# A two-layer gated cross-attention kernel: new order of work at its beginning and at the ends of both attentions

## Chip, cores and metric

The kernel runs on one core of a Trainium2 chip. The metric is device time in microseconds (us) of one execution. TensorE multiplies 128-row matrices and writes PSUM, ScalarE and VectorE evacuate PSUM, GpSimd works on SBUF alone, and SyncE issues all DMAs from one queue.

## What is computed

Four sequences of 256 rows and 512 features (`x`), each with 64 context rows (`ctx`). Two layers, each a cross-attention and a gated FFN, added to `x` with a scalar gate:

```
x = x + tanh(g_xattn[0]) * attn0(layernorm(x), ctx)    # K, V from ctx and x; 32 heads of 128, 4 KV heads
x = x + tanh(g_ffn[0])   * ffn0(layernorm(x))          # silu(x Wg ag) * (x Wu au), Wd, ad; 1376 wide
x = x + tanh(g_xattn[1]) * attn1(layernorm(x), ctx, mask)  # K, V from ctx alone, RMS-normed q and k; 8 KV heads
x = x + tanh(g_ffn[1])   * ffn1(layernorm(x))          # 1792 wide
```

All inputs and the output are fp32, but for the weights of `ffn1`, which are fp16.

## The kernel before

**Precision.** A product of two fp32 operands is three matmuls: each operand is split in a high part (ScalarE copies to fp32r) and a low part (VectorE or GpSimd subtracts the high part), and high*high, high*low and low*high are accumulated (two matmuls with the fp16 weights of the second FFN). So each intermediate has an evacuation on ScalarE (`ac_...`) followed by one on VectorE (`ve_...`), and each loaded weight has `split_hi` on ScalarE (L702) and `split_lo` on GpSimd (L986).

**Queues.** Each engine executes its own list in written order; semaphores carry what one waits for of another (`wait_ge`). The order on every engine is written by hand, function by function: `pe_...`, `ac_...`, `ve_...`, `po_...`. Matrices are streamed through a ring of four stage buffers by SyncE.

**Beginning.** SyncE loads x tiles 0 and 1, the weights of K and V of the first head group, the context, x tiles 2 to 7, and the stages. Layer norm of batch b (two tiles of 128 rows): VectorE takes statistics (`ve_ln_stats`, L395 to L400), GpSimd raises the variance to the power -0.5 (`po_ln`, L405), VectorE normalizes (`ve_ln_norm`, L413), TensorE transposes (`pe_ln`, L420), ScalarE and VectorE split (`ac_ln` L426, `ve_ln_lo` L432). `pe_attn0` computes K and transposed V of context (n=2), of the first (n=0) and of the second two sequences (n=1), then Q of blocks 0 to 3 and the scores of units 0 and 1, and enters the loop.

**Attention 0.** A unit is one batch with two heads; a head group has 16 units, `pe_unit0` runs unit i and the scores of unit i+2 and the Q of block i+4. A unit transposes its probabilities in three steps (`pe_pT`, L536), after GpSimd has doubled the context part (`po_dup`, L1005), multiplies with V (`pe_pv`) and with Wo (`pe_wo`, L563), and VectorE adds to x (`ve_add0`, L882). The last four units of the last group stand in `pe_tail0`, `ac_tail0`, `ve_tail0` and `po_tail0`, where the layer norm of batches 0 and 1 for the FFN is woven in. `pe_ffn` then computes gate and up of block 0 (`pe_gu`), the output products of unit 15 (`pe_tail0_ffn`), gate and up of block 1, and the first down product (`pe_down`, L1087), which needs all additions of attention 0.

**Attention 1.** A unit is one batch with four heads, eight units in a turn of the loop, `pe_unit1`. Its scores (`pe_s1`, L1332) lie two units ahead and its Q three; GpSimd scales the logits by the RMS of q (`po_rms`, `po_log_rms`), adds the mask, subtracts the maximum that VectorE finds and multiplies the exps by the reciprocal sum (`po_norm1`); `pe_p1T` (L1347) transposes, `pe_vw` (L1363) computes V Wo, and `pe_o1` (L1374) the output. The last turn is unrolled with `last=True`. In units 6 and 7 it has the layer norm of batches 0 and 1. The FFN follows only after all additions.

## Time and profile before

| | us |
|---|---|
| median of three runs | 1586.78 |
| lowest, highest | 1585.9, 1587.21 |
| the profiled execution | 1584.82 |
| its span in the profile | 1583.0 |
| TensorE busy in it | 1530.9 |
| VectorE, ScalarE, GpSimd busy | 1052.2, 802.1, 514.6 |

Times in the rows are us from the start of the span. Matmuls are pipelined: the busy time of one covers its fill and its drain, so the cost of one in a row of many is the distance between two starts. The granted clock is 1.00 at 2.4 GHz and 0.50 at 1.2 GHz.

### The profile page before, as it was taken

The page shows a single profiled execution, that of the slowest core. Times are in us where ns is not written, and L with a number is a line of the kernel's source. Part 1 is how long each engine was busy: PE and PEld are TensorE (multiplying, and loading weights), DVE is VectorE, ACT ScalarE, POOL GpSimd, SP SyncE. Part 2 cuts the span into 40 slices and gives each one's busy share as a digit, 9 for nine tenths or more (in the row PEclk, how much of TensorE's full clock was granted, in tenths as well). Part 3 has the DMA queues.
Part 4 walks back from the last instruction along what each step waited for, and adds up shares of the span by engine and source line. Part 5 has one row for each costly group of instructions (what it writes and reads, how often), then busy time and mean ns, then how long its engine had stood idle before and what let it go on. Part 6 is the DMA issues. An engine that isn't in the chain of part 4 may idle for free.

```text
span 1583.0 us, 24806 instructions
## 1 busy us (share of the span) xinstructions
PE 1530.9 (97%) x8472; PEld 1310.2 (83%) x8472; DVE 1052.2 (66%) x2286; ACT 802.1 (51%) x1602; POOL 514.6 (33%) x373
## 2 busy tenths in 40 slices
PE   6999999999999999999899999999999999979998
PEld 5788887888788888888688787899999999957887
DVE  5677667776677676877741525888888888864232
ACT  4455455554455545555343334656666666535443
POOL 3111111111112111111244445667766776530000
PEclk9999999999999999999999999999999999989999
DMA  6000100000000000000022334011111211002222
GB/s 195 1 28 28 41 28 16 28 32 23 30 27 28 14 15 27 28 21 14 27 89 91 97 99 137 28 55 54 53 40 40 66 40 28 11 14 70 70 70 87
DMA packets 102492, 74.60 MB, mean 47 GB/s; under 512 B 33904, under 2 KB 89200, under 8 KB 102384
## 3 DMA queue, kind: packets, MB, share of 16 engines
q1 hardware_dynamic: 102384, 73.23, 15.6%
q8 instruction: 59, 0.97, 0.2%
q14 instruction: 49, 0.40, 0.1%
HBM read 71.12 MB, written 2.10 MB: 46 GB/s over the span
## 4 chain that ended last, share of the span: by engine, by line
PE 66%; issue 22%; DVE 6%; POOL 5%; ACT 1%; DMA 0%; SPq 0%; POOLq 0%; DVEq 0%; ACTq 0%
PE bank_a L453 14%; PE bank_s L453 11%; PE bank_t L1374 6%; PE bank_b L453 5%; PE bank_t L1087 5%; PE bank_s L1332 3%; PE bank_s L495 3%; PE bank_b L563 3%; PE bank_t L1363 2%; PE bank_t L563 2%; PE bank_t L536 2%; PE bank_t L453 2%; PE bank_b L1087 2%; POOL wq_lo L986 1%; POOL wo_lo L986 1%
## 5 line engine op out<-in xcount | busy, mean ns | idle before, releaser
L1005 POOL TENSOR_TENSOR prob<-prob,ones 128x256 f32<-128x256 f32 x64 | 39.2, 613 | 618.0 <-ACT prob L726 618.0
L726 ACT ACTIVATE prob<-bank_s,nmax 128x320 f32<-128x320 f32 x256 | 132.7, 523 | 131.1 <-DVE nmax L854 131.1
L453 PE MATMUL bank_a<-xT_hi,wq_hi 128*128 128x512 f32 (+1 forms) x512 | 179.6, 351 | 1.1 <-DVE qT_lo L864 1.1
L453 PE MATMUL bank_a<-xT_lo,wq_hi 128*128 128x512 f32 (+1 forms) x512 | 173.6, 339 | 0.0
L453 PE MATMUL bank_a<-xT_hi,wq_lo 128*128 128x512 f32 (+1 forms) x512 | 173.2, 338 | 0.0
L772 ACT ACTIVATE pT_hi<-bank_t 128x512 fp32r<-128x512 f32 x188 | 106.0, 597 | 106.1 <-PE bank_t L536 101.2
L854 DVE TENSOR_REDUCE nmax<-bank_s 128x1 f32<-128x320 f32 x256 | 115.7, 486 | 32.2 <-PE bank_s L495 32.2
L453 PE MATMUL bank_s<-xT_lo,gu_hi 128*128 128x512 f32 x300 | 118.7, 396 | 0.0
L453 PE MATMUL bank_s<-xT_hi,gu_hi 128*128 128x512 f32 x300 | 118.7, 396 | 0.0
L882 DVE SCALAR_TENSOR_TENSOR x_sb<-bank_b,gain,x_sb 128x512 f32<-128x512 f32 x128 | 95.2, 743 | 24.5 <-PE bank_b L563 24.4
L536 PEld LDWEIGHTS bank_t<-ident,prob 128*128 128x128 f32 x752 | 89.8, 141 | 24.8 <-issue 6.8
L536 PE MATMUL bank_t<-ident,prob 128*128 128x128 f32 x752 | 104.8, 275 | 5.6 <-issue 4.8
L453 PEld LDWEIGHTS bank_a<-xT_hi,wq_lo 128*128 128x128 f32 x512 | 96.9, 189 | 12.0
L453 PEld LDWEIGHTS bank_a<-xT_lo,wq_hi 128*128 128x128 f32 x512 | 96.5, 188 | 9.9
L453 PEld LDWEIGHTS bank_a<-xT_hi,wq_hi 128*128 128x128 f32 x512 | 96.6, 189 | 9.1 <-DVE qT_lo L864 1.6
L889 DVE TENSOR_TENSOR pT_lo<-bank_t,pT_hi 128x512 fp32r<-128x512 f32 x124 | 85.8, 692 | 24.0 <-ACT pT_hi L772 22.1
L882 DVE SCALAR_TENSOR_TENSOR x_sb<-bank_t,gain,x_sb 128x512 f32<-128x512 f32 x128 | 95.1, 743 | 0.5 <-PE bank_t L563 0.5
L897 DVE TENSOR_TENSOR oT_lo<-bank_s,oT_hi 128x512 fp32r<-128x512 f32 x62 | 42.9, 692 | 73.3 <-ACT oT_hi L776 73.3
L1672 DVE TENSOR_TENSOR vw_lo<-bank_t,vw_hi 64x512 fp32r<-64x512 f32 x128 | 87.6, 684 | 2.0
L1144 ACT ACTIVATE h_hi<-h 128x512 fp32r<-128x512 f32 x50 | 31.6, 632 | 112.4 <-DVE h L1183 60.3
L986 POOL TENSOR_TENSOR gu_lo<-stage,gu_hi 128x1024 fp32r<-128x1024 f32 x22 | 52.7, 2396 | 106.4 <-ACT gu_hi L1121 106.4
L1483 ACT ACTIVATE vw_hi<-bank_t 64x512 fp32r<-64x512 f32 x128 | 75.7, 591 | 12.2 <-PE bank_t L1363 9.8
(279 smaller groups left out, 4618.8 us busy)
## 6 DMA issues: line engine op xcount, KB each, us to landing
stage<-in_wq SPq DMA_DIRECT2D x16, 512.0 KB, 3.7
stage<-in_wo SPq DMA_DIRECT2D x16, 512.0 KB, 3.7
stage<-in_wq1T SPq DMA_DIRECT2D x16, 512.0 KB, 3.6
stage<-in_wo1T SPq DMA_DIRECT2D x16, 512.0 KB, 3.7
stage<-in_wg0T SPq DMA_DIRECT2D x22, 256.0 KB, 3.0
stage<-in_wu0T SPq DMA_DIRECT2D x22, 256.0 KB, 3.4
stage<-in_wd0T SPq DMA_DIRECT2D x22, 256.0 KB, 3.4
stage<-in_wg1T SPq DMA_DIRECT2D x28, 128.0 KB, 2.3
```

The lines of the kernel that those rows point to most:

```text
L453: mm = pe.matmul(out_ap, a(c), b(c), start=first and c == chunks[0] and n == 0, stop=last and c == chunks[-1] and n == len(passes) - 1)
L536: mm = pe.transpose(pT_bank_of(i, step, last)[:, j * P:(j + 1) * P], pT_chunk(i, j, c), ident[:, :])
L563: mm = pe.matmul(wo_bank[c][:, :], o[:, q0:q0 + P], w[:, par, hh, :], start=n == 0, stop=n == 2)
L726: ac.activation(prob[:, i % 2, j, 0:KVL0], bank_s[j % 2][:, 0:KVL0], ACT.Exp, bias=nmax[:, j:j + 1], accum_out=rsum[:, i % 2, j:j + 1]).th ...
L772: ac.activation(pT_hi[:, PT_ORDER[step], :], pT_bank_of(i, step, last)[:, :], ACT.Copy).then_inc(a_thi, 1)
L854: ve.tensor_reduce(nmax[:, j:j + 1], bank_s[j % 2][:, 0:KVL0], AX_X, ALU.max, negate=True).then_inc(a_max, 1)
L882: ve.scalar_tensor_tensor(out=x_sb[:, t, :], in0=wo_bank[c][:, :], scalar=gain[:, i % 2, j:j + 1], in1=x_sb[:, t, :], op0=ALU.mult, op1=AL ...
L889: ve.tensor_tensor(pT_lo[:, c, :], bank[:, :], f32(pT_hi[:, c, :]), ALU.subtract).then_inc(a_tlo, 1)
L986: po.tensor_tensor(dst, src, f32(hi), ALU.subtract).then_inc(done, 1)
L1087: mm = pe.matmul(ffn_acc[q][:, :], t[h][:, par, q * P:(q + 1) * P], t[w][:, par, :], start=f == 0 and k == 0, stop=f == nf - 1 and k == le ...
L1374: mm = pe.matmul(o1_bank[:, :], p[:, hp, c * P:(c + 1) * P], w[:, i // 2 % 2, i % 2, hp, :], start=hp == 0 and k == 0, stop=hp == 1 and k ...
L1672: ve.tensor_tensor(vw_lo[rows, a, b, c, :], w1_bank[rows, :], f32(vw_hi[rows, a, b, c, :]), ALU.subtract).then_inc(b_wlo, 1)
```

## The change

**Beginning.** The context is loaded first, then x of batch 0, the weights of K, of V (a semaphore for each), x of batch 1, the first stage, the rest. Context and weights are split in halves. TensorE first runs 48 transposes of the identity. The normalization moves from VectorE to ScalarE (`ac_ln_norm`: scale and bias), and GpSimd computes its bias (`po_ln_start`: add, multiply by -1, power, multiply). Q of blocks 0 and 1 and the scores of units 0 and 1 stand ahead of K and V of the second half, Q alternates between two banks, and `pe_k_hi_first` runs the products with the high part of x ahead of those with the low part.

**End of attention 0.** ScalarE's evacuations of transposed probabilities stand ahead of two exps; statistics, variance and additions are in a new order on VectorE; the normalization is on ScalarE with its bias from GpSimd (`po_ln_bias`). Gate and up of FFN blocks 0 and 1 are computed in column halves (`pe_gu_half`: the columns of x tiles 0 and 1, then those of 2 and 3; 256 columns a matmul where `pe_gu` has 512), with unit 15's output products and the transposes of batch 1 between them.

**End of attention 1.** Units 4 to 7 have an order of their own (`pe_tail1` and its fellows, with a second buffer pair for the transposed probabilities), the same gate and up halves between the products of units 6 and 7, and unit 7's output product (`pe_tail1_last`) behind them. The FFN's banks are chosen anew for this.

The core of the diff, added lines alone except in `po_tail0` (the lines that they replace are in the functions above; eight leading spaces are cut):

```diff
...
 def _(sp):
...
+    def load_x(t):
...
+    def load_stream(n):
...
+    sp.dma_start(prob[:, 0, :, 0:BATCH * CTX], ctxT.rearrange("(c p) n -> p c n", p=P)).then_inc(s_ctx, 16)
+    for t in range(TB):
+        load_x(t)
+    sp.dma_start(kv_stage[:, 0, :, :], k_rows(wk0, 0, HD)).then_inc(s_wk0, 16)
+    sp.dma_start(kv_stage[:, 1, :, :], k_rows(wv0, 0, HD)).then_inc(s_kvst, 16)
+    for t in range(TB, 2 * TB):
+        load_x(t)
+    load_stream(0)
+    for t in range(2 * TB, NT):
+        load_x(t)
+    for n in range(1, RING):
+        load_stream(n)
...
+def ve_ln_moments(ve, b):
+    for t in (2 * b, 2 * b + 1):
+        ve_ln_sums(ve, t, lambda t: x_after[0](ve, t))
+    for t in (2 * b, 2 * b + 1):
+        ve.wait_ge(l_stats, t + 1)
+        ve.bn_aggr(ln_mv[:, t, :], ln_stats[:, t, :]).then_inc(l_mv, 1)
+def po_ln_start(po, b):
+    po.wait_ge(l_mv, 2 * b + 2)
+    po.tensor_tensor(ln_var[:, 2 * b:2 * b + 2], ln_mv[:, 2 * b:2 * b + 2, 1], eps[:, 0:2],
+                     ALU.add).then_inc(l_var, 1)
+    po_ln_bias(po, 0, b, b + 1)
+def po_ln_bias(po, k, b, nmean_done):
+    po.wait_ge(l_var, BATCH * k + b + 1)
+    po.tensor_tensor(ln_bias[:, 2 * b:2 * b + 2], ln_mv[:, 2 * b:2 * b + 2, 0], neg_one[:, 0:2],
+                     ALU.mult).then_inc(l_nmean, 1)
+    po_ln(po, k, b)
+    po.wait_ge(l_nmean, nmean_done)
+    po.wait_ge(l_rstd, BATCH * k + b + 1)
+    po.tensor_tensor(ln_bias[:, 2 * b:2 * b + 2], ln_bias[:, 2 * b:2 * b + 2], ln_rstd[:, 2 * b:2 * b + 2],
+                     ALU.mult).then_inc(l_bias, 1)
+def ac_ln_norm(ac, k, b, bias_done):
+    ac.wait_ge(l_bias, bias_done)
+    if BATCH * k + b >= 2:
+        ac.wait_ge(l_tr, NT * k + 2 * b - 2)
+    if b > 0:
+        ac.wait_ge(l_xn, NT * k + 2 * b)
+    for t in (2 * b, 2 * b + 1):
+        ac.activation(ln_out[:, t % 4, :], x_sb[:, t, :], ACT.Identity, bias=ln_bias[:, t:t + 1],
+                      scale=ln_rstd[:, t:t + 1]).then_inc(l_xn, 1)
 def ve_ln_norm(ve, k, b):
...
+    for step in range(3):
+        pe_pT(pe, g, 15, step, True)
...
+    pe.wait_ge(a_tlo, 3 * KV0 * UNITS0 - 2)
+    pe_ln(pe, 1, 0, ln1_banks[0])
...
 def pe_tail0_ffn(pe, g):
+    pe.wait_ge(l_hi, NT + 2)
+    pe_gu_half(pe, 0, 0, 0, 0, NT + 2)
...
+    pe_gu_half(pe, 0, 1, 1, 0, NT + 2)
+    pe_ln(pe, 1, 1, ln1_banks[1])
...
+    pe.wait_ge(l_hi, NT + 4)
+    pe_gu_half(pe, 0, 0, 0, SEQ, NT + 4)
+    pe_gu_half(pe, 0, 1, 1, SEQ, NT + 4)
+WARM = 48
+def pe_k_hi_first(pe, bank, n, tiles):
+    rhs_hi, rhs_lo = kv_rhs(n)
+    pe.wait_ge(l_hi, tiles)
+    for c in range(KC):
+        for k, w in enumerate((wkv_hi, wkv_lo)):
+            pe.matmul(bank[:, :], w[:, 0, c, :], rhs_hi(c), start=c == 0 and k == 0, stop=False)
+    pe.wait_ge(l_lo, tiles)
+    for c in range(KC):
+        mm = pe.matmul(bank[:, :], wkv_hi[:, 0, c, :], rhs_lo(c), start=False, stop=c == KC - 1)
+    mm.then_inc(a_k, 1)
 def pe_attn0(pe):
+    for n in range(WARM):
+        pe.transpose(bank_a[:, 0:P], ident[:, :], ident[:, :])
...
+    pe.wait_ge(a_wk0_lo, 1)
+    pe.wait_ge(s_clo, 2)
...
+    pe.wait_ge(a_wkv_lo, 1)
...
+    pe_k_hi_first(pe, k_bank[0], 0, 4)
...
+        pe_q(pe, 0, 0, part, q_bank[0])
+    pe.wait_ge(a_vTc, 2)
+    pe_v(pe, v_bank[0], 0)
+    pe_v(pe, v_bank[1], 1)
...
+        pe_q(pe, 0, 1, part, q_bank[1], evacuated=1)
...
+    pe.wait_ge(a_klo, 1)
+    pe_ln(pe, 0, 2, ln0_banks[2])
+    pe.wait_ge(a_vlo, 2)
+    pe_ln(pe, 0, 3, ln0_banks[3])
...
+    pe_k_hi_first(pe, k_bank[1], 1, NT)
...
+    pe_vT(pe, vT_bank[1], 1)
+    pe.wait_ge(a_klo, 3)
+    for part in range(2):
+        pe_q(pe, 0, 2, part, q_bank[0], evacuated=1)
+    pe.wait_ge(a_vTc, 3)
+    pe_v(pe, v_bank[0], 2)
+    pe_v(pe, v_bank[1], 3)
+    pe.wait_ge(a_qlo, 2)
+    for part in range(2):
+        pe_q(pe, 0, 3, part, q_bank[1], evacuated=1)
...
+        for step in range(3):
+            ac_pT(ac, g, i + 1, step, True)
+        ac_exp(ac, g, i + 2, 2)
+        ac_exp(ac, g, i + 2, 3)
...
+    ac_ln_norm(ac, 1, 0, 5)
...
+    for step in range(3):
+        ac_pT(ac, g, 15, step, True)
+    ac_ln(ac, 1, 0, ln1_banks[0])
+    ac_gu(ac, 0, 1, 1, 0, 0)
...
+    ac_ln_norm(ac, 1, 1, 6)
+    ac_ln(ac, 1, 1, ln1_banks[1])
 def ac_attn0(ac):
...
 def ve_tail0(ve, g):
+    def x1(t):
+        x_after[1](ve, t)
...
+        if i == 13:
+            ve_ln_sums(ve, 0, x1)
+            ve_ln_sums(ve, 1, x1)
...
+        ve_gain(ve, g, i + 1)
...
+            ve_ln_var(ve, 1, 0)
...
+        if i == 12:
+            ve_add0(ve, g, i, 1, 1)
...
+    ve_add0(ve, g, 13, 1, 1)
...
+    ve_ln_lo(ve, 1, 0, ln1_banks[0])
...
+    ve_gain(ve, g, 15)
...
+    ve_ln_stats(ve, 1, 1, x1)
+    ve_add0(ve, g, 15, 0, 0)
+    ve_add0(ve, g, 15, 0, 1)
+    ve_ln_lo(ve, 1, 1, ln1_banks[1])
+    ve_add0(ve, g, 15, 1, 0)
+    ve_add0(ve, g, 15, 1, 1)
 def ve_attn0(ve):
...
 def po_tail0(po, g):
...
+    po_ln_bias(po, 1, 0, 5)
...
-    po_ln(po, 1, 0)
-    po_ln(po, 1, 1)
...
+    po_ln_bias(po, 1, 1, 6)
 def po_attn0(po):
...
+    for w, banks, done in ((0, ffn_g[n], s["gate"]), (1, ffn_u[n], s["up"])):
         def part(name):
...
+def pe_gu_half(pe, n, m, ms, c0, lo_done):
+    t, s = ffn_t[n], F[n]
+    pe.wait_ge(s["gu_lo" if n == 0 else "gu_hi"], m + 1)
+    pe.wait_ge(s["h"], m + 1)
+    cols = slice(c0, c0 + SEQ)
+    w_hi = ["gu_hi"] + ["gu_lo"] * (n == 0)
+    both = ((0, ffn_g[n][ms % 2], s["gate"]), (1, ffn_u[n][ms % 2], s["up"]))
+    for w, bank, _ in both:
+        for c in range(KC):
+            for k, name in enumerate(w_hi):
+                pe.matmul(bank[:, cols], t[name][:, ms % 2, w, c, :], xT_hi[:, c, cols],
+                          start=c == 0 and k == 0, stop=False)
+        if w == 0:
+            pe.wait_ge(l_lo, lo_done)
+    for w, bank, done in both:
+        for c in range(KC):
+            mm = pe.matmul(bank[:, cols], t["gu_hi"][:, ms % 2, w, c, :], xT_lo[:, c, cols],
+                           start=False, stop=c == KC - 1)
+        if c0:
+            mm.then_inc(done, 1)
 def pe_down(pe, n, m, ms):
...
+def pe_tail1(pe, jj):
+    pe_p1T(pe, jj, 4, True)
+    pe_s1(pe, jj, 6, 0)
+    pe_vw(pe, jj, 3, 0)
+    pe_q1(pe, jj, 7, 0)
+    pe_o1(pe, jj, 4, 0)
+    pe_s1(pe, jj, 6, 1)
+    pe_vw(pe, jj, 3, 1)
+    pe_q1(pe, jj, 7, 1)
+    pe_s1(pe, jj, 7, 0)
+    pe_p1T(pe, jj, 5, True)
+    pe_o1(pe, jj, 4, 1)
+    pe_vw(pe, jj, 3, 2)
+    pe_o1(pe, jj, 5, 0, p1T_odd)
+    pe_vw(pe, jj, 3, 3)
+    pe_o1(pe, jj, 5, 1, p1T_odd)
+    pe_s1(pe, jj, 7, 1)
+def pe_tail1_ffn(pe, jj):
+    pe.wait_ge(b_add, 2 * BATCH * KV1 - 1)
+    pe_ln(pe, 3, 0, ln3_banks[0])
+    pe_p1T(pe, jj, 6, True)
+    pe_o1(pe, jj, 6, 0)
+    pe.wait_ge(l_hi, 3 * NT + 2)
+    pe_gu_half(pe, 1, 0, 0, 0, 3 * NT + 2)
+    pe_o1(pe, jj, 6, 1)
+    pe.wait_ge(b_add, 2 * BATCH * KV1)
+    pe_gu_half(pe, 1, 1, 1, 0, 3 * NT + 2)
+    pe_ln(pe, 3, 1, ln3_banks[1])
+    pe_p1T(pe, jj, 7, True)
+    pe.wait_ge(l_hi, 3 * NT + 4)
+    pe_gu_half(pe, 1, 0, 0, SEQ, 3 * NT + 4)
+    pe_gu_half(pe, 1, 1, 1, SEQ, 3 * NT + 4)
+def pe_tail1_last(pe, jj):
+    for c in range(TB):
+        pe_o1(pe, jj, 7, c, p1T_odd)
+    pe.wait_ge(b_acc, 1 + 2 * BATCH * KV1)
 def pe_attn1(pe):
...
+def ac_tail1(ac, jj):
+    ac_p1T(ac, jj, 4)
+    ac_cross(ac, jj, 6, 0)
+    ac_vw(ac, jj, 3, 0)
+    ac_exp1(ac, jj, 5)
+    ac_q1(ac, jj, 7, 0)
+    ac_cross(ac, jj, 6, 1)
+    ac_vw(ac, jj, 3, 1)
+    ac_q1(ac, jj, 7, 1)
+    ac_cross(ac, jj, 7, 0)
+    ac_p1T(ac, jj, 5, p1T_odd)
+    ac_vw(ac, jj, 3, 2)
+    ac_exp1(ac, jj, 6)
+    ac_gu(ac, 1, 0, 0, 0, 0)
+    ac_ln_norm(ac, 3, 0, 7)
+    ac_vw(ac, jj, 3, 3)
+    ac_ln(ac, 3, 0, ln3_banks[0])
+    ac_cross(ac, jj, 7, 1)
+    ac_p1T(ac, jj, 6)
+    ac_gu(ac, 1, 1, 1, 0, 0)
+    ac_ln_norm(ac, 3, 1, 8)
+    ac_ln(ac, 3, 1, ln3_banks[1])
+    ac_exp1(ac, jj, 7)
+    ac_p1T(ac, jj, 7, p1T_odd)
 def ac_attn1(ac):
...
+def ve_tail1(ve, jj):
+    def x3(t):
+        x_after[3](ve, t)
+    ve_log_max(ve, jj, 5)
+    ve_p1T(ve, jj, 4)
+    ve_s1(ve, jj, 6, 0)
+    ve_rec1(ve, jj, 5)
+    ve_vw(ve, jj, 3, 0)
+    ve_q1(ve, jj, 7, 0)
+    ve_s1(ve, jj, 6, 1)
+    ve_add1(ve, jj, 4, 0)
+    ve_vw(ve, jj, 3, 1)
+    ve_q1(ve, jj, 7, 1)
+    ve_ln_sums(ve, 0, x3)
+    ve_p1T(ve, jj, 5, p1T_odd)
+    ve_add1(ve, jj, 4, 1)
+    ve_log_max(ve, jj, 6)
+    ve_ln_sums(ve, 1, x3)
+    ve_ln_var(ve, 3, 0)
+    ve_vw(ve, jj, 3, 2)
+    ve_add1(ve, jj, 5, 0)
+    ve.wait_ge(b_var, nth(jj, 7))
+    ve_s1(ve, jj, 7, 0)
+    ve_rec1(ve, jj, 6)
+    ve_vw(ve, jj, 3, 3)
+    ve_add1(ve, jj, 5, 1)
+    ve_ln_lo(ve, 3, 0, ln3_banks[0])
+    ve_p1T(ve, jj, 6)
+    ve_s1(ve, jj, 7, 1)
+    ve_ln_stats(ve, 3, 1, x3)
+    ve_add1(ve, jj, 6, 0)
+    ve_log_max(ve, jj, 7)
+    ve_add1(ve, jj, 6, 1)
+    ve_rec1(ve, jj, 7)
+    ve_ln_lo(ve, 3, 1, ln3_banks[1])
+    ve_p1T(ve, jj, 7, p1T_odd)
+def ve_tail1_last(ve, jj):
+    for c in range(TB):
+        ve_add1(ve, jj, 7, c)
 def ve_attn1(ve):
...
+def po_tail1(po, jj):
+    po_log_sub(po, jj, 5)
+    po_norm1(po, jj, 5)
+    po_rms(po, jj, 6)
+    po_log_rms(po, jj, 6)
+    po_log_mask(po, jj, 6)
+    po_log_sub(po, jj, 6)
+    po_ln_bias(po, 3, 0, 7)
+    po_norm1(po, jj, 6)
+    po_rms(po, jj, 7)
+    po_ln_bias(po, 3, 1, 8)
+    po_log_rms(po, jj, 7)
+    po_log_mask(po, jj, 7)
+    po_log_sub(po, jj, 7)
+    po_norm1(po, jj, 7)
 def po_attn1(po):
...
+    ac.sem_inc(s_kvst, 16)
...
+    for c in (0, 2):
+        split_hi(ac, cT_hi[:, c:c + 2, :], prob[:, 0, c:c + 2, 0:BATCH * CTX], s_chi)
+    ac_wkv_first(ac)
+    ac_ln_norm(ac, 0, 0, 1)
...
+    ac_ln_norm(ac, 0, 1, 2)
+    ac_k(ac, 0, 0, k_bank[2], 2)
...
+    ac_ln_norm(ac, 0, 2, 3)
+    ac_k(ac, 0, 1, k_bank[0], 0)
+    ac_ln_norm(ac, 0, 3, 4)
+    ac_vT(ac, 0, 1, vT_bank[0], 0)
...
+    ac_q(ac, 0, 0, q_bank[0])
+    ac_v(ac, 0, 0, v_bank[0])
+    ac_v(ac, 0, 1, v_bank[1])
+    ac_q(ac, 0, 1, q_bank[1])
+    ac_exp(ac, 0, 0, 0)
+    ac_exp(ac, 0, 0, 1)
+    ac_ln(ac, 0, 2, ln0_banks[2])
+    ac_ln(ac, 0, 3, ln0_banks[3])
+    ac_exp(ac, 0, 0, 2)
+    ac_exp(ac, 0, 0, 3)
+    ac_exp(ac, 0, 1, 0)
+    ac_exp(ac, 0, 1, 1)
...
+    ac_k(ac, 0, 2, k_bank[1], 1)
+    ac_exp(ac, 0, 1, 2)
+    ac_exp(ac, 0, 1, 3)
...
+    ac_q(ac, 0, 2, q_bank[0])
+    ac_v(ac, 0, 2, v_bank[0])
+    ac_v(ac, 0, 3, v_bank[1])
+    ac_q(ac, 0, 3, q_bank[1])
...
+    ac_ffn(ac, 1, lambda eng: eng.wait_ge(b_wlo, 4 * BATCH * KV1))
...
 def _(ve):
...
+    ve_ln_moments(ve, 0)
+    ve_ln_moments(ve, 1)
...
+    ve_k(ve, 0, 0, k_bank[2], 2)
...
+    ve_ln_moments(ve, 2)
+    ve_ln_moments(ve, 3)
...
+    ve_q(ve, 0, 0, q_bank[0])
+    ve_v(ve, 0, 0, v_bank[0])
+    ve_v(ve, 0, 1, v_bank[1])
+    ve_q(ve, 0, 1, q_bank[1])
+    ve_max(ve, 0, 0, 0)
+    ve_max(ve, 0, 0, 1)
+    ve_ln_lo(ve, 0, 2, ln0_banks[2])
+    ve_max(ve, 0, 0, 2)
+    ve_max(ve, 0, 0, 3)
+    ve_ln_lo(ve, 0, 3, ln0_banks[3])
+    ve_max(ve, 0, 1, 0)
+    ve_max(ve, 0, 1, 1)
+    ve_k(ve, 0, 2, k_bank[1], 1)
+    ve_max(ve, 0, 1, 2)
+    ve_max(ve, 0, 1, 3)
...
```

## Rows read from the trace of the kernel before

**Rows 1.** The page, its first line of busy times and the granted clock in 40 slices (tenths).

```profile
PE 1530.9 (97%) x8472; PEld 1310.2 (83%) x8472; DVE 1052.2 (66%) x2286; ACT 802.1 (51%) x1602; POOL 514.6 (33%) x373
...
PEclk9999999999999999999999999999999999989999
```

**Rows 2.** Timeline of TensorE, 0 to 60 us: start, us, engine, line, operation, [idle before <- releaser].

```profile
12.67 0.55 PE L453 MATMUL bank_s<-cT_hi,wkv_hi 128*128 128x256 f32 x1 [3.03 <-POOL cT_lo L986]
...
15.37 1.26 PE L420 MATMUL bank_s<-ident,ln_out 128*128 128x128 f32 x8
16.38 0.36 PE L453 MATMUL bank_b<-cT_hi,wkv_hi 128*128 128x256 f32 x1
...
18.20 0.50 PE L453 MATMUL bank_a<-xT_hi,wkv_hi 128*128 128x512 f32 x1
...
21.10 1.04 PE L420 MATMUL bank_t<-ident,ln_out 128*128 128x128 f32 x8
...
27.38 0.49 PE L453 MATMUL bank_s<-xT_hi,wkv_hi 128*128 128x512 f32 x1 [1.57 <-DVE xT_lo L432]
...
54.22 1.03 PE L536 MATMUL bank_t<-ident,prob 128*128 128x128 f32 x8
```

**Rows 3.** Timeline of TensorE at the end of attention 0.

```profile
765.12 0.51 PE L547 MATMUL bank_a<-pT_hi,v_hi 128*128 128x512 f32 x1 [0.93 <-ACT pT_hi L772]
...
771.58 0.80 PE L563 MATMUL bank_b<-wo_hi,oT_hi 128*128 128x512 f32 x1 [4.10 <-DVE oT_lo L897]
...
774.31 1.91 PE L420 MATMUL bank_s<-ident,ln_out 128*128 128x128 f32 x8
...
796.72 0.40 PE L1087 MATMUL bank_t<-wd_hi,h_hi 128*128 128x512 f32 x1
```

**Rows 4.** Windows: stretch, length, busy PE, PEld, DVE, ACT, POOL, granted clock, DMA share, GB/s.

```profile
425.00:430.00 5.00, 2.69 (x15) 2.09 (x13) 3.01 (x6) 1.51 (x5) 0.61 (x1) 0.88 0.04 11
430.00:435.00 5.00, 5.00 (x23) 4.08 (x22) 2.39 (x5) 1.79 (x3) 0.00 (x0) 0.78 0.03 7
768.00:772.00 4.00, 0.42 (x1) 0.42 (x2) 3.96 (x11) 0.17 (x1) 1.39 (x2) 0.77 0.00 0
772.00:776.00 4.00, 4.00 (x14) 3.34 (x14) 2.63 (x4) 0.60 (x1) 0.00 (x0) 0.50 0.00 0
1400.00:1405.00 5.00, 4.08 (x13) 3.40 (x14) 1.86 (x4) 0.26 (x1) 1.71 (x2) 0.50 0.01 3
```

**Rows 5.** Timeline of TensorE at the end of attention 1.

```profile
1374.69 0.60 PE L1347 MATMUL bank_t<-ident,prob1n 128*128 128x128 f32 x4
...
1400.92 0.80 PE L1374 MATMUL bank_t<-vw_hi,p1T_hi 128*128 128x512 f32 x1 [4.77 <-DVE p1T_lo L1637]
...
1408.15 0.55 PE L1374 MATMUL bank_t<-vw_hi,p1T_hi 128*128 128x512 f32 x1 [2.78 <-DVE x_sb L1678]
...
1426.70 0.39 PE L1087 MATMUL bank_t<-wd_hi,h_hi 128*128 128x512 f32 x1
```

**Rows 6.** The page, DMA issues: KB each, median us from issue to landing.

```profile
stage<-in_wq SPq DMA_DIRECT2D x16, 512.0 KB, 3.7
```

**Rows 7.** Timeline of all engines, 0 to 50 us; lines of ScalarE and GpSimd.

```profile
6.26 0.71 POOL L405 TENSOR_TENSOR ln_rstd<-ln_var,neg_half 128x2 f32<-128x2 f32 x1 [4.70 <-DVE ln_var L400]
...
7.76 2.47 POOL L986 TENSOR_TENSOR wkv_lo<-kv_stage,wkv_hi 128x1024 fp32r<-128x1024 f32 x1 [0.78 <-ACT wkv_hi L702]
...
8.90 1.06 ACT L702 ACTIVATE cT_hi<-prob 128x1024 fp32r<-128x1024 f32 x1 [1.22 <-DMA prob<-in_ctxT]
...
22.22 2.41 POOL L986 TENSOR_TENSOR wq_lo<-stage,wq_hi 128x1024 fp32r<-128x1024 f32 x1 [1.12 <-DVE ln_out L413]
...
49.21 0.61 POOL L1005 TENSOR_TENSOR prob<-prob,ones 128x256 f32<-128x256 f32 x1 [18.80 <-ACT prob L726]
```

**Rows 8.** The page, costliest groups: count, busy us, mean ns, idle before.

```profile
L772 ACT ACTIVATE pT_hi<-bank_t 128x512 fp32r<-128x512 f32 x188 | 106.0, 597 | 106.1 <-PE bank_t L536 101.2
...
L889 DVE TENSOR_TENSOR pT_lo<-bank_t,pT_hi 128x512 fp32r<-128x512 f32 x124 | 85.8, 692 | 24.0 <-ACT pT_hi L772 22.1
```

268 lines of the change are left out of this document (91 added, 177 removed).

## The prediction, made before the changed kernel had run

> **What bounds the kernel now.** I read the page first: TensorE is busy for 97% of the span, and its granted clock is full in all slices but one [rows 1]. So only time in which TensorE waits, or runs at the half level, can be won. I then listed TensorE's instructions in order of time where the page's slices show less than nine tenths, and asked for the idle time ahead of each. Three stretches stand out, and they are the three that the change rewrites.
>
> The beginning: TensorE starts real work at 12.67 us, behind the GpSimd subtraction that makes the low part of the context, and reaches the loop at 54.22 [rows 2]. The first twelve matmuls of 256 columns take 2.70 us (12.67 to 15.37); the same twelve a little later fit into 1.82 (16.38 to 18.20, with a wait of 0.28 in it; 0.12 each). The array runs at half rate until about 16. From 12.67 to 54.22 are 41.55 us; the work at full rate, 33.2, is eight projections of twelve 512-column matmuls at 2.87 (18.20 to 21.10), two context ones at 1.44, three times eight transposes at 0.8 (21.10, less the last one's tail), 1.4 for V and 3.5 for eight scores. The rest is waiting (the 1.57 us ahead of 27.38 is one of six) and the cold array.
>
> The end of attention 0: between the last P V product (765.12) and the output product at 771.58 TensorE waits 4.10 us for VectorE, whose queue holds the statistics of four tiles ahead of the subtraction that TensorE needs; 774.31 shows eight transposes at 1.91 us, against 1.04 at 21.10 [rows 2, 3]. The windows name the reason: granted clock 0.77, then 0.50 after that gap [rows 4], the lower level of 1.2 GHz. The end of attention 1 has three such gaps (4.77, 2.78 and a third of 2.2) because score, softmax, transpose and output product of the last two units follow each other with nothing between, and again the clock is 0.50 in 1400 to 1405 [rows 4, 5].
>
> **Part 1, the beginning.** The context is issued first instead of fifth. A 512 KB load with the queue to itself lands after 3.7 us [rows 6]; here it shares with x, whose first tiles, the weights of K and V, x of batch 1, wq and then the rest follow it in that order on the one queue, so I take 4.8 (bounds 4.4 and 8.90, where ScalarE got it before [rows 7]). ScalarE splits it in two halves and GpSimd follows: 2.47 us per 1024 columns [rows 7], so the low part is complete at 7.8. Behind it GpSimd's queue holds the normalization of batch 0: add, negate, power, multiply. The power costs 0.71 [rows 7]; the three others are in no row. Bounds: nothing, and 0.71. I take 0.2, because a multiply of 128x256 costs only 0.61 [rows 7]. With handovers that is 1.5, so 9.3. ScalarE normalizes two tiles (0.6 each, as its evacuations of the same size [rows 8]), TensorE transposes, and K of the context starts at 11.1 while GpSimd has finished its half of the weights (1.24) at 10.5. That is 1.6 earlier, and at full rate it takes 1.44 instead of 2.70 if the 48 transposes ahead of it have lifted the clock. If a third of them run at 0.21 and the rest at 0.1 (an eighth of 1.91 and of 1.04, less a tail of 0.2), they end at about 8.3, ahead of the first real one at 10.1.
>
> Then the waits of the new order. (a) Tiles 2 and 3 wait for x, statistics and again 1.5 us of GpSimd: transposed by 14.3, a wait of 1.0. K and V of the first half then run to 21.4. (b) On ScalarE the normalization of batch 2 stands ahead of the copy of K. It waits for GpSimd, which first takes wq (2.41 us [rows 7]; its high part is ready at 17.45), then the four small operations: 21.4. The copy of K ends at 23.1, its low part at 23.8, and TensorE, which now waits for K ahead of the first Q, stands 2.4 us. (c) Scores of unit 1 need the exps of unit 0, whose maxima stand on VectorE behind the low part of batch 2: 2.3 us. (d) The first Q of the loop waits for block 3, projected last: 0.5. So 11.1 + 33.2 + 1.0 + 2.4 + 2.3 + 0.1 for joins gives the loop at 50.1, and 0.5 for (d). Against 54.22: **3.6 us gained**; 6.2 of waits come back in new places.
>
> **Part 2, the end of attention 0.** Evacuations of the transposed probabilities move ahead of two exps on ScalarE and behind nothing new on VectorE, so the 0.93 us ahead of 765.12 and its like one unit earlier go, with a short handover each: 2.9 us by the last P V. The statistics leave VectorE's critical stretch, but GpSimd now takes the normalization of batch 0 (negate, power, multiply: 1.3 us, from 764.1) ahead of the copy of unit 15's probabilities (0.61), so TensorE, free at 764.0, waits till 766.2. ScalarE also has that normalization ahead of unit 14's output: its high part ends at 767.2, low at 767.9 (0.692 [rows 8]); TensorE's transposes fill 1.2 of it and 0.5 is idle. So 4.10 becomes 2.2 + 0.5. Output product, transposes, P V: 773.4. Then gate and up of blocks 0 and 1 in four halves: 96 matmuls of 256 columns at 0.12 (11.5 us) for 48 of 512 at 0.233 (11.2), 0.3 dearer. In return the first halves need only tiles 0 and 1, and unit 15's products and the last transposes lie between. Gate and up end at 788.6. Silu's table load, `h` and its low part end at 788.2, just ahead of that. The down product starts at 788.6 instead of 796.72 [rows 3]: **8.1 us gained**, counted with a full clock in the new version.
>
> **Part 3, the end of attention 1.** Without a wait, TensorE's work from 1374.69 to the down product is 34.3 us (eight output products of six matmuls at 1.39, two Q projections at 2.88, four V Wo products at 0.7, four halves of scores at 0.96, 64 matmuls of gate and up at 0.12, 3.0 of transposes): the new order could start it at 1409, against 1426.70 [rows 5]. Queues in their written order take back: the fourth V Wo product waits for VectorE's low part of the third (1.7, to 1392.4); unit 6's output product for ScalarE's copy of its probabilities, behind two normalizations and two copies (2.5); its second half 0.4; the transposes of unit 7 for the long chain of it, which waits for GpSimd's power over eight columns behind the normalization of batch 1, mask, maximum, exp (3.5); the last output product stands on VectorE behind `h` (1.0), and the down product, whose third bank it shares, waits for the last addition (0.9). Sum 10.0 with 0.7 of joins: 1419.7. **7.0 us gained**, again at full clock.
>
> **The clock.** Gaps of 2 us have pulled it down here: in 425 to 430 TensorE is busy for 2.69 of 5 us and 0.88 is granted [rows 4]. The new version keeps gaps of 2.2 (end 0), 2.5 and 3.5 (end 1). With the next window (0.78) that is 3.4 us at the lower level (0.12 and 0.22 of 5 us, over a half). Each end may keep one such stretch, of which half is lost, 1.7. Bounds for both together: nothing, and what the rows show of before, 5.8 us at the lower level in 768 to 776 and 5.0 in 1400 to 1405, which cost half, 5.4. I take 3.4. The warm transposes are the other clock item, below.
>
> **The sum.** 3.6 + 8.1 + 7.0 = 18.7, less 3.4 for the clock: 15.3. The profiled execution took 1584.82 (span 1583.0 and 1.8 around it) and goes to 1569.5; the median of the runs shown, 1586.78, lies 2.0 above it, so the forecast for the median is **1571.5**.
>
> **Rivals.**
> A, the clock stays full in both ends, since their gaps are now cut up by work: 18.7 gained, 1568.1. For: the 1.57 gap at 27.38 left the array fast. Against: the 2.3 gap in 425 to 430. Chance 0.15.
>
> B, the 48 transposes don't bring the array up. The trace has no row of transposes alone for long; the eight at 15.37 run between slow matmuls and those of 16.38 are fast. If none of them counts, they cost 0.21 each, last from 1.6 to 11.7, and stand ahead of the real ones in TensorE's queue: K of the context starts at 13.4, at half rate, and batch 1 is transposed 2.9 us later than in the sum. Forecast 1574.4. Chance 0.15. The Trainium skill (TensorE: Matmul & The Clock Gate, Part 4: PE-mode transpose) says that transposes do not count as activity that lifts the clock. By that rule this rival is the case.
>
> C, GpSimd's small operations cost as much as its power (0.7): three more in each of three serial normalizations, 1.5 more each at the beginning (4 us, as the second hides part), 1.0 at the end of attention 0 and 0.5 in the last: 5.5 lost, 1577. For: the only small one seen costs 0.71. Against: 0.61 for 128 times as many columns. Chance 0.12.
>
> D, the waits only change places: VectorE and GpSimd run their queues in written order with handovers that I sum at little, and each of the three gains shrinks to what the clock takes back, within 3 us of before: 1586. For: every end has DVE or GpSimd queued with little slack. Against: the 4.10, 4.77 and 2.78 are bare waits, twice as long as what replaces them. Chance 0.08.
>
> E, slower: the array falls back to half rate in the whole beginning. Place: from K of the context to the loop. The new beginning keeps gaps of 1.0, 2.4 and 2.3. Price: each us of full-rate work at half rate costs one us; all 33.2 of it would cost 33, time 1601. It decides from 15.3 + 3 = 18 us of such work on. Against: gaps of 1.57 among it cost nothing before. Chance 0.06.
>
> **How the numbers follow.** Forecast 0.44, A 0.15, B 0.15, C 0.12, D 0.08, E 0.06. Faster by over 0.2% (3.2 us, about what a measurement can tell from no change): 0.44 + 0.15 + 0.15 + 0.12 = 0.86. Same: 0.08. Slower: 0.06. The range leaves D and E out (0.14). Its low end is A with small operations on GpSimd at nothing (3 us): 1565. Its high end takes C with the clock's cost of before (5.4 for 3.4) and a context that lands two us later than taken: 1581.
>
> **What would show it.** K of the context at 11.1 and at 0.12 a matmul (B: 0.225, after 13); the first GpSimd add near 0.2 us (C: 0.7); a wait of TensorE for K's low part near 21 to 24; the loop's first transposes near 50; GpSimd's copy of unit 15 behind its normalization, and unit 14's output product at 767.9 less the 3.6 of the beginning, against 771.58; the two down products 11.7 and 18.7 us earlier than 796.72 and 1426.70; at most one stretch at 0.50 in each end. The prediction is wrong if the loop bodies, FFNs or the start of attention 1 change their lengths, or if the clock costs in the ends what it did.

## Result and profile after

| us | before | after |
|---|---|---|
| median | 1586.34 (4 runs) | 1563.12 (4 runs) |
| lowest, highest | 1584.58, 1587.21 | 1561.84, 1564.35 |
| ratio after/before, 95% interval | | 0.9854, 0.9841 to 0.9866 |
| profiled execution, its span | 1584.82, 1583.0 | 1564.35, 1561.4 |

The change gains 23.2 us. The forecast was 1571.5, with a range of 1565 to 1581: the direction was right, the size was not, and the time lies 1.9 us below the low end of the range. The page looks as before [rows 1]: TensorE 98% busy in place of 97%.

```profile
PE 1522.5 (98%) x8600; PEld 1320.9 (85%) x8600; DVE 1039.9 (67%) x2266; ACT 814.0 (52%) x1620; POOL 518.8 (33%) x397
...
PEclk9999999999999999999999999999999999989999
```

The timeline of TensorE in the beginning of the changed kernel (start, us, engine, line, operation, idle time before it and its releaser), which answers to [rows 2]:

```profile
1.68 8.00 PE L736 MATMUL bank_a<-ident 128*128 128x128 f32 x48 [1.68 <-POOL ident L2085]
10.44 1.36 PE L477 MATMUL bank_t<-ident,ln_out 128*128 128x128 f32 x8 [0.77 <-ACT ln_out L462]
11.56 0.36 PE L510 MATMUL bank_s<-cT_hi,wkv_hi 128*128 128x256 f32 x1
11.76 0.28 PE L510 MATMUL bank_s<-cT_lo,wkv_hi 128*128 128x256 f32 x1
11.88 0.28 PE L510 MATMUL bank_s<-cT_hi,wkv_lo 128*128 128x256 f32 x1
...
24.89 0.50 PE L510 MATMUL bank_a<-xT_hi,wq_hi 128*128 128x512 f32 x1 [2.81 <-DVE k_lo L946]
...
37.23 0.38 PE L555 MATMUL bank_s<-k_hi,qT_hi 128*128 128x320 f32 x1 [2.24 <-ACT prob L810]
```

K of the context starts at 11.56 (forecast 11.1) and its matmuls are 0.12 apart: full rate. The loop's first transposes start at 52.28, against 54.22, where 50.1 and 0.5 of wait were forecast. The end of attention 0, which answers to [rows 3]:

```profile
761.91 1.09 PE L596 MATMUL bank_t<-ident,prob 128*128 128x128 f32 x8 [1.72 <-POOL prob L1081]
764.10 0.50 PE L623 MATMUL bank_b<-wo_hi,oT_hi 128*128 128x512 f32 x1 [0.66 <-DVE oT_lo L974]
784.82 0.40 PE L1184 MATMUL bank_t<-wd_hi,h_hi 128*128 128x512 f32 x1
```

The 4.10 us are 1.72 + 0.66 (forecast 2.2 + 0.5), and the down product stands 11.9 us earlier than 796.72, where the two forecast terms make 11.7. The end of attention 1, which answers to [rows 5]:

```profile
1384.73 0.50 PE L1472 MATMUL bank_t<-vw_hi,p1T_hi 128*128 128x512 f32 x1 [2.06 <-DVE p1T_lo L1796]
1397.32 1.11 PE L1445 MATMUL bank_t<-ident,prob1n 128*128 128x128 f32 x4 [3.34 <-POOL prob1n L1999]
1406.54 0.50 PE L1472 MATMUL bank_t<-vw_hi,wk_hi 128*128 128x512 f32 x1 [0.84 <-DVE x_sb L1837]
1409.05 0.50 PE L1184 MATMUL bank_t<-wd_hi,h_hi 128*128 128x512 f32 x1 [0.84 <-DVE x_sb L1837]
```

Here too the waits are the forecast ones (2.5, 3.5, 1.0, 0.9 were named; the 1.7 ahead of the fourth V Wo product came as 1.34). The windows (stretch, length, busy PE, PEld, DVE, ACT, POOL, granted clock, DMA share, GB/s), which answer to [rows 4]:

```profile
34.00:39.00 5.00, 2.76 (x13) 2.47 (x14) 3.91 (x8) 3.72 (x11) 0.00 (x0) 0.86 0.01 2
235.00:240.00 5.00, 2.80 (x15) 2.19 (x14) 2.96 (x6) 1.51 (x5) 0.61 (x1) 0.90 0.04 11
...
1385.00:1390.00 5.00, 5.00 (x24) 4.57 (x24) 3.27 (x14) 1.05 (x2) 3.65 (x6) 0.66 0.24 56
...
1395.00:1400.00 5.00, 2.69 (x13) 2.69 (x14) 2.73 (x5) 1.70 (x4) 1.04 (x1) 0.61 0.00 0
1400.00:1405.00 5.00, 5.00 (x29) 4.87 (x29) 1.38 (x2) 3.88 (x6) 0.00 (x0) 0.70 0.10 26
```

One per microsecond, these windows show the lower clock in stretches of which each costs 1.7 us (the sum of one less the granted clock). The kernel before has seven, at 429 us, two at 770 to 777 and four between 1398 and 1419. The changed kernel has six up to TensorE's last work, two of them new: after the wait of 2.24 us in the beginning, and at the first return of attention 0's loop. Three are in the end of attention 1, none in the end of attention 0.

Comparing the starts of the same products in both traces gives the surprise. P V of unit 0 stands 1.6 us earlier, that of unit 61 3.9, the down product of FFN 0 11.9, the start of attention 1 14.3, the same at its last units 14.4, the down product of FFN 1 17.65, the last one 21.6. So the three rewritten stretches brought 1.6 + 8.0 + 3.2 = 12.8, and **8.8 us came from code in which nothing was changed**: the loop of attention 0 and both FFNs. The form rows of the FFN's gate and up products (count | busy us, mean ns) say where; first before, then after:

```profile
L453 PE MATMUL bank_s<-xT_lo,gu_hi 128*128 128x512 f32 x300 | 118.7, 396 | 0.0
```

```profile
L510 PE MATMUL bank_s<-xT_lo,gu_hi 128*128 128x512 f32 x224 | 87.2, 389 | 0.0
```

The same matmul is 7 ns shorter. What the change does to it can only be indirect: it declares three small tiles (`ln_bias`, `neg_one`, `eps`) ahead of all weight buffers, which move up by 96 bytes per partition, from byte 108320 to 108416, while `xT_hi` and `xT_lo` (32896 and 49280) stay.

### The profile page after: what moved, and what is told of

The parts are those of the page before. It is cut to its first block, busy times and chain, and to the rows that moved or that the text cites. A ratio compares the mean times of both kernels' runs of the same rounds, so it can differ in the third digit from the quotient of the medians.

```text
span 1561.4 us, 25099 instructions
## 1 busy us (share of the span) xinstructions
PE 1522.5 (98%) x8600; PEld 1320.9 (85%) x8600; DVE 1039.9 (67%) x2266; ACT 814.0 (52%) x1620; POOL 518.8 (33%) x397
## 4 chain that ended last, share of the span: by engine, by line
PE 89%; DVE 5%; POOL 2%; issue 2%; ACT 2%; DMA 0%; SPq 0%; DVEq 0%; ACTq 0%; POOLq 0%
PE bank_a L510 19%; PE bank_s L510 8%; PE bank_b L510 7%; PE bank_s L555 7%; PE bank_t L1472 5%; PE bank_t L596 5%; PE bank_b L623 5%; PE bank_t L623 5%; PE bank_t L1184 5%; PE bank_t L510 4%; PE bank_s L1427 3%; PE bank_t L1461 2%; PE bank_s L610 2%; PE bank_s L607 2%; PE bank_s L608 2%
## 5 line engine op out<-in xcount | busy, mean ns | idle before, releaser
L510 PE MATMUL bank_a<-xT_hi,wq_hi 128*128 128x256 f32 (+1 forms) x504 | 175.4, 348 | 3.4 <-DVE k_lo L946 2.8
L510 PE MATMUL bank_a<-xT_hi,wq_lo 128*128 128x256 f32 (+1 forms) x504 | 170.3, 338 | 0.0
L510 PE MATMUL bank_a<-xT_lo,wq_hi 128*128 128x256 f32 (+1 forms) x504 | 169.9, 337 | 0.0
L510 PE MATMUL bank_s<-xT_hi,gu_hi 128*128 128x512 f32 x224 | 87.2, 389 | 0.0
L510 PE MATMUL bank_s<-xT_lo,gu_hi 128*128 128x512 f32 x224 | 87.2, 389 | 0.0
L1054 POOL TENSOR_TENSOR wq_lo<-stage,wq_hi 128x1024 fp32r<-128x1024 f32 x32 | 77.3, 2417 | 19.2 <-ACT wq_hi L786 19.2
```

Of the source, the lines that this page charges most:

```text
L510: mm = pe.matmul(out_ap, a(c), b(c), start=first and c == chunks[0] and n == 0, stop=last and c == chunks[-1] and n == len(passes) - 1)
L1054: po.tensor_tensor(dst, src, f32(hi), ALU.subtract).then_inc(done, 1)
```

## Experiments

In each, "transposes" or "fillers" are 128x128 transposes of the identity whose result nobody reads; in the diffs a filler's count stands as a number where the kernel has it in a tuple. The half-clock stretches are counted in windows of 1 us of the profiled execution. "Faster" and "slower" are against the changed kernel's 1563.12 where nothing else is named. The 95% interval of each ratio reaches 1.7 to 2.7 us to either side, so a difference of under 3 us between two of these kernels is not clear by the times alone.

### 1. Do the addresses do it? (e1 to e4)

```diff
+        spacer = sb(ctx, "spacer", [P, 24])   # e1: 96 bytes, in the kernel before
         wq_hi = sb(r0, "wq_hi", [P, 2, KC, 2 * HD], F32R)
```

> The kernel before, with 96 unused bytes per partition allocated ahead of the weight buffers, so that wq, wkv, gu0, gu1 and all that is allocated behind them lie 96 bytes higher, at the addresses that they have in the changed kernel (byte 108416 in place of 108320); xT_hi and xT_lo stay where they were. No instruction is changed. The theory of the addresses (products of 512 columns with xT as moving operand go at 0.229 in place of 0.2333 us because the weights now start at a multiple of 64 bytes): about 8.8 us faster, 1577.5, with the FFN steps 0.21 and 0.15 us shorter. The rival (the FFN's new choice of PSUM banks, the place of the code, or what other engines do): as before, 1586.3.

Measured: 1574.16, ratio to before 0.9928 (0.9914 to 0.9941). The kernel before becomes 11.5 us faster without a changed instruction.

```profile
L454 PE MATMUL bank_s<-xT_lo,gu_hi 128*128 128x512 f32 x300 | 116.8, 389 | 0.0
```

The opposite, 160 bytes more in the changed kernel:

```diff
+        spacer = sb(ctx, "spacer", [P, 40])
         wq_hi = sb(r0, "wq_hi", [P, 2, KC, 2 * HD], F32R)
```

> The changed kernel, with 160 unused bytes per partition ahead of the weight buffers, so that they start at byte 108576, which is the address of before (108320) plus 256, and no multiple of 64. The theory of the addresses: the 8.8 us go, about 1572, and the 512-column products are back at 0.2333. The rival: nothing changes, 1563.

Measured: 1571.06, 0.9911 (0.9896 to 0.9926); the matmuls are back.

```profile
L511 PE MATMUL bank_s<-xT_lo,gu_hi 128*128 128x512 f32 x224 | 88.6, 395 | 0.0
```

Two more shifts of the kernel before, for the rule, 32 and 64 bytes:

```diff
+        spacer = sb(ctx, "spacer", [P, 8])     # e3; [P, 16] in e4
         wq_hi = sb(r0, "wq_hi", [P, 2, KC, 2 * HD], F32R)
```

> The kernel before with 32 unused bytes ahead of the weight buffers: they start at 108352, a multiple of 64 but not of 128. If a multiple of 64 is what counts: 1577.5, as with 96 bytes. If only a multiple of 128 does, or the distance of 96 itself: 1586.3. The rival that addresses do nothing: 1586.3 as well.

Measured: 1575.84, 0.9940 (0.9927 to 0.9954).

> The kernel before with 64 unused bytes ahead of the weight buffers: they start at 108384, 32 bytes past a multiple of 64, as before. If the multiple of 64 counts: 1586.3, no gain. If any shift against the old place helps: below 1580.

Measured: 1581.19, 0.9970 (0.9959 to 0.9982). So the addresses are the cause of the gain in untouched code, and the rule that I had (a multiple of 64 bytes) is wrong: 64 bytes more also help a little. The shift is worth 11.5 us in the kernel before (e1) and 7.9 in the changed one (e2). The work itself differs alike in both pairs; but e2's profile has four stretches of half clock where the changed kernel's has six, and the mean granted clock of its four executions is 0.995 to 0.997, against 0.992 to 0.994.

### 2. Each part undone (e5 to e8)

All four keep the addresses of the changed kernel. In e5 to e7 the functions of one part are those of before on all engines.

```diff
-            for n in range(WARM):
-                pe.transpose(bank_a[:, 0:P], ident[:, :], ident[:, :])
             pe_ln(pe, 0, 0, ln0_banks[0])
-            pe.wait_ge(a_wk0_lo, 1)
-            pe.wait_ge(s_clo, 2)
+            pe.wait_ge(a_wkv_lo, 1)
+            pe.wait_ge(s_clo, 1)
             pe_k(pe, k_bank[2], 2)
...
-            for t in range(TB):
-                load_x(t)
+            for t in range(TB):
+                sp.dma_start(x_sb[:, t, :], x_rows[t]).then_inc(s_x[t], 16)
+            load_kv(sp, 0)
```

> The changed kernel with the beginning of before (loads in the old order, no transposes ahead, LayerNorm 0 normalised on the vector engine, the old orders of all five engines up to the loop of attention 0); both ends and all addresses stay those of the changed kernel. My theory: the beginning is worth what the prediction said of it, 3.6 us, or the 1.6 that the first P.V product shows between the two traces; the runs of before with shifted addresses reach their first P.V product at 57.9 to 58.7 in place of 57.30, so I expect 3: 1566. The rival that the beginning carries the unexplained 8.8 us: 1572 or more.

Measured: 1562.70, 0.9855 (0.9838 to 0.9871), level with the changed kernel: **by these times the new beginning nets nothing**, although the changed kernel's trace is ahead at the first P V product (55.70 against 57.10). The undo is not a clean one: e5 also meets one stretch of half clock in the end of attention 1, where the changed kernel meets three (e14 below takes that difference out). The windows of e5 show what it does not have:

```profile
34.00:39.00 5.00, 3.78 (x23) 2.94 (x23) 1.62 (x3) 1.88 (x5) 0.00 (x0) 1.00 0.00 0
235.00:240.00 5.00, 3.29 (x19) 2.55 (x17) 3.82 (x8) 2.07 (x8) 0.61 (x1) 1.00 0.04 10
```

```diff
             pe_pv(pe, g, 14, True)
-            for step in range(3):
-                pe_pT(pe, g, 15, step, True)
+            pe_pT(pe, g, 15, 0, True)
             pe_wo(pe, g, 14, 0)
...
-            pe.wait_ge(l_hi, NT + 2)
-            pe_gu_half(pe, 0, 0, 0, 0, NT + 2)
+            pe.wait_ge(l_lo, NT + NT // 2)
+            pe_gu(pe, 0, 0, 0)
             pe_wo(pe, g, 15, 0)
```

> The changed kernel with the end of attention 0 and the entry into FFN 0 of before (all engines); beginning, end of attention 1 and addresses stay. The prediction's term of 8.1 us at full clock, which the traces bear out with 8.0: 1571. The rival that the waits only change places once the clock and the first FFN step are counted in: 1565 or less.

Measured: 1567.02, 0.9881 (0.9865 to 0.9898): 3.9 us slower, half of what was expected.

```profile
767.87 0.50 PE L623 MATMUL bank_b<-wo_hi,oT_hi 128*128 128x512 f32 x1 [4.10 <-DVE oT_lo L969]
...
792.13 0.39 PE L1173 MATMUL bank_t<-wd_hi,h_hi 128*128 128x512 f32 x1
```

The wait of 4.10 us is back, and the down product is 7.3 later than 784.82. But from the first to the last down product of FFN 0 e6 takes 173.1 us and the changed kernel 174.1 (a new wait of 0.80 us in its first step), and the rest up to FFN 1's down product 447.7 against 450.1, with two stretches of half clock fewer: 7.3 - 1.0 - 2.4 = 3.9. The edit leaves the order in attention 1 as it was, so the 2.4 hang on when the work arrives there; they can be chance as well.

```diff
-            for i in range(BATCH):
+            for i in range(UNITS1):
                 pe_unit1(pe, KV1 // 2 - 1, i, True)
-            pe_tail1(pe, KV1 // 2 - 1)
...
-        ffn_g = [(bank_s[0], bank_s[1]), (bank_a, bank_s[0])]
-        ffn_u = [(bank_o, bank_a), (bank_b, bank_s[1])]
+        ffn_g = [(bank_s[0], bank_s[1]), (bank_s[0], bank_s[1])]
+        ffn_u = [(bank_o, bank_a), (bank_o, bank_a)]
```

> The changed kernel with the end of attention 1, the entry into FFN 1 and FFN 1's PSUM banks of before; beginning, end of attention 0 and addresses stay. The prediction's term of 7.0 us less its share of the clock: 1569. The reading of the two traces (3.2 us gained up to the first down product, because the clock still drops in the new end): 1566.3. The rival that FFN 1's new banks carry the shorter FFN steps (0.15 us each, 4 us in all): 1570 and FFN 1 back at 152.0 us from its first to its last down product, in place of 148.1.

Measured: 1568.09, 0.9881 (0.9865 to 0.9898): 5.0 slower. FFN 1 takes 148.4 from its first to its last down product, where the changed kernel takes 148.1, so its new PSUM banks do next to nothing. The four executions of e7 lie between 1564.95 and 1570.72, so the 5.0 is a rough figure; the profiled one is the slowest, with a mean granted clock of 0.988 where the others have 0.992 to 0.994. In it, TensorE met the lower clock in the old end for 20 us:

```profile
1388.00:1393.00 5.00, 4.00 (x12) 3.31 (x13) 1.95 (x4) 0.18 (x1) 1.71 (x2) 0.50 0.00 0
1393.00:1398.00 5.00, 2.22 (x7) 1.53 (x7) 2.70 (x5) 1.53 (x3) 1.04 (x1) 0.50 0.00 0
1398.00:1403.00 5.00, 2.81 (x10) 1.92 (x9) 3.37 (x8) 1.54 (x2) 0.69 (x1) 0.50 0.01 2
1403.00:1408.00 5.00, 5.00 (x17) 4.21 (x16) 2.31 (x5) 1.19 (x2) 0.00 (x0) 0.50 0.23 54
```

```diff
-        WARM = 48
+        WARM = 0
```

> The changed kernel without the 48 transposes of the identity at its start. If they warm the array: the K product of the context (12 products of 256 columns at 11.56, now 0.12 us apart) goes at half rate, 0.23 apart, and with it the LayerNorm transposes and the first part of vT: 1.4 to 3 us slower, 1564.5 to 1566, unless part of it is taken up by the wait of 2.81 us for k_lo at 22 us. If transposes do not warm it: no change, 1563, with the K product as fast as before the edit.

Measured: 1566.13, 0.9874 (0.9858 to 0.9891), 3.0 slower. Without the transposes the same matmuls are 0.21 apart until about 14:

```profile
11.96 0.56 PE L510 MATMUL bank_s<-cT_hi,wkv_hi 128*128 128x256 f32 x1
12.32 0.41 PE L510 MATMUL bank_s<-cT_lo,wkv_hi 128*128 128x256 f32 x1
12.53 0.41 PE L510 MATMUL bank_s<-cT_hi,wkv_lo 128*128 128x256 f32 x1
```

The granted clock is 1.00 from 6.9 us on with the transposes and from 14.2 without. So 48 transposes, and nothing else before them, do bring the array to full rate. The Trainium skill (TensorE: Matmul & The Clock Gate, Part 4: PE-mode transpose) says that transposes don't count as activity that lifts the clock; for these fp32 ones the measurement decides against it. They end at 9.68 and TensorE then still waits 0.77 us for the first normalized tile, so they cost nothing.

### 3. Does idle time bring the lower clock? (e9, e10, e12)

```diff
             pe_vT(pe, vT_bank[0], 0)
+            pe_fill(pe, bank_s[0], 20)
             pe.wait_ge(a_klo, 2)
...
             pe_scores(pe, 0, 0, 3)
+            pe_fill(pe, bank_a, 14)
             pe_scores(pe, 0, 1, 0)
```

> The changed kernel with 20 and 14 transposes of the identity (0.1 us each at full clock) put into the two long waits of its beginning, the 2.81 us ahead of the first q product and the 2.24 us ahead of the scores of unit 1; they write PSUM banks that nobody reads and nothing waits for them. My theory of why the new beginning nets nothing (e5): its trace stands 1.4 to 3 us ahead at the first P.V product, but one stretch of half clock (34.5 to 37.9) more follows on the wait, and one more at the first return of the loop (235.8 to 239.2), each worth 1.7 us. If the idle wait is what costs the clock: the stretch in the beginning goes, 1561.4, and with it perhaps the second, 1559.7. The rival that the half clock comes wherever it will: 1563, with another drop in its place. If the fillers only delay: 1563.5.

Measured: 1559.35, 0.9828 (0.9814 to 0.9841), 3.8 faster, with a mean granted clock of 0.994 to 0.997 over its five executions (0.992 to 0.994 in the changed kernel). Both stretches are gone, though one appeared at 11 us instead:

```profile
10.00:15.00 5.00, 4.64 (x25) 4.41 (x26) 2.79 (x7) 4.06 (x7) 3.12 (x6) 0.66 1.06 379
...
35.00:40.00 5.00, 4.29 (x30) 3.83 (x29) 4.13 (x8) 3.83 (x13) 0.00 (x0) 1.00 0.01 2
233.00:238.00 5.00, 2.71 (x16) 2.09 (x14) 3.82 (x7) 1.51 (x5) 0.61 (x1) 1.00 0.02 7
```

All profiles together bear the first one out: of the kernels with the new beginning, the eight in which the wait of 2.24 us is bare have one to three stretches between 20 and 50 us, and the three in which it is filled (e9, e13, e16) have none there. The stretch at the loop's first return is another matter: e13 and e16 have it again with the same filler, and e2 and e11 lack it without one.

```diff
             pe_p1T(pe, jj, 6, True)
+            pe_fill(pe, bank_a, 14)
             pe_o1(pe, jj, 6, 0)
...
             pe_ln(pe, 3, 1, ln3_banks[1])
+            pe_fill(pe, bank_t[0], 22)
             pe_p1T(pe, jj, 7, True)
```

> The changed kernel with 14 and 22 transposes of the identity in the two long waits of the end of attention 1, the 2.06 us for p1T_lo and the 3.34 us for prob1n (at half clock the second would last 0.9 us longer than the wait). If the idle time costs the clock: the half clock between 1382 and 1400 goes, up to three stretches of 1.7 us, 1558 to 1560, which is the 3.8 us by which the end missed its forecast. If the clock in the ends doesn't depend on it: 1563 to 1564.

Measured: 1559.28, 0.9828 (0.9815 to 0.9842), 3.8 faster, with a mean granted clock of 0.995 to 0.997 over its five executions. In the end of attention 1 the clock stays full:

```profile
1393.65 2.56 PE L723 MATMUL bank_t<-ident 128*128 128x128 f32 x22
1397.16 0.66 PE L1449 MATMUL bank_t<-ident,prob1n 128*128 128x128 f32 x4 [0.94 <-POOL prob1n L2005]
```

```profile
1385.00:1390.00 5.00, 4.43 (x28) 3.63 (x27) 4.30 (x18) 0.69 (x2) 2.70 (x5) 1.00 0.23 52
1390.00:1395.00 5.00, 5.00 (x42) 4.84 (x41) 1.35 (x2) 3.09 (x5) 3.28 (x3) 1.00 0.01 3
1395.00:1400.00 5.00, 4.06 (x36) 3.82 (x34) 2.73 (x5) 2.16 (x4) 1.04 (x1) 1.00 0.00 1
```

The data that the real transposes wait for comes no earlier; the work behind them goes at full rate. The same holds in every profile of the new end: with the two fillers (e10, e13, e14, e16) it has no stretch of half clock, and without them (the changed kernel, e2, e5, e6, e8, e9, e11, e12) it has one to three. From FFN 0's last to FFN 1's first down product it is 446.8 us (1.7 of them for a stretch at 966, ahead of attention 1's loop), against 450.1.

```diff
-            ac_ln_norm(ac, 0, 2, 3)
             ac_k(ac, 0, 1, k_bank[0], 0)
+            ac_ln_norm(ac, 0, 2, 3)
```

> The changed kernel with one swap on the scalar engine in the beginning: k_hi of batch half 0 is copied ahead of the normalisation of LayerNorm tiles 4 and 5 (which waits for x until 22.1 us). The wait for k_lo ahead of the first q product falls from 2.81 to under 0.5 us, q then starts as wq_lo comes (20.7): 2.3 us earlier. By the waits alone: 1561. By the clock as well (no long wait, no stretch of half clock after it): 1559. The rival: the wait moves on to LayerNorm tiles 4 to 7, whose transposes now come before x is normalised: 1563.

Measured: 1557.95, 0.9820 (0.9807 to 0.9834), 5.2 faster. The wait of 2.81 is gone, and one of 1.01 at 25.13 us is left in that stretch; the loop starts at 49.73 in place of 52.28. The rest, 2.6, goes with stretches of half clock (one in the end of attention 1 in place of three), which that swap cannot have reached but by the time at which TensorE comes there. The stretches at 36 and 238 us are still there, as the bare wait of 2.24 us is, so the wait of 2.81 was not what brought them.

### 4. Do the gains add, and what is the address rule? (e11, e13 to e16)

```diff
         r1 = ExitStack()
+        sb(r1, "spacer", [P, 24])              # attention 1 alone; FFN 1 moves by 128 bytes
```

> The changed kernel with the buffers of attention 1 alone 96 bytes higher (they start at 108512 in place of 108416), and FFN 1's buffers 128 bytes higher, which leaves them at a multiple of 128 bytes. In the runs so far 24 units of attention 1's loop take 286.5 us with the buffers 0 or 32 bytes past a multiple of 128, 284.2 with 64, 283.4 with 96. The theory that this offset against xT and the rest decides: 283.4 for those units, 4 us less over all 32, 1559. If it was something else in those two runs (the place of all buffers together): 286.5 and 1563.

Measured: 1563.44, 0.9857 (0.9842 to 0.9872): no gain. The units that this text counts as 24 are 22; they took 285.1 us, and FFN 1's step rose from 5.44 to 5.55, though its buffers still lay at a multiple of 128.

e13 joins the swap of e12, the second filler of e9 and both of e10:

```diff
+            pe_fill(pe, bank_a, 14)
             pe_scores(pe, 0, 1, 0)
...
+            pe_fill(pe, bank_a, 14)
             pe_o1(pe, jj, 6, 0)
...
+            pe_fill(pe, bank_t[0], 22)
             pe_p1T(pe, jj, 7, True)
...
-            ac_ln_norm(ac, 0, 2, 3)
             ac_k(ac, 0, 1, k_bank[0], 0)
+            ac_ln_norm(ac, 0, 2, 3)
```

> The changed kernel with the swap of e12 (k_hi ahead of the normalisation), the filler of 14 transposes ahead of the scores of unit 1 of e9, and both fillers of e10 in the end of attention 1. If the gains are each of their own place: 5.2 (swap) plus 3.8 (end) plus up to 1.7 (the stretch after the wait of 2.24 us), 1552.4 to 1554.1. If the half clock only moves to another place, or the swap's gain was the phase of the clock: 1556 to 1558.

Measured: 1557.35, 0.9817 (0.9804 to 0.9830). The gains don't add: swap and fillers together are, within the spread, what the swap is alone. The ends of attention 1 are at full clock, but 11 us and the first return of the loop have their stretches.

e14 is e5 with the fillers of e10:

```diff
+            pe_fill(pe, bank_a, 14)
             pe_o1(pe, jj, 6, 0)
...
+            pe_fill(pe, bank_t[0], 22)
             pe_p1T(pe, jj, 7, True)
```

> The changed kernel with the old beginning (e5) and the fillers in the end of attention 1 (e10). If the beginning is worth nothing by itself: 1559.3, as e10. If e5 was level with the changed kernel only because its end of attention 1 happened to meet one stretch of half clock where the changed kernel meets three: e5's own end can win little, 1561, and e10 stands 2 us or so ahead of it, which would be the worth of the new beginning.

Measured: 1560.99, 0.9841 (0.9828 to 0.9855), 1.7 behind e10, which differs from it by the beginning alone. The intervals of the two overlap. The mean granted clock is 0.998 to 1.000 over e14's five executions and 0.995 to 0.997 over e10's: the old beginning takes longer and loses less to the clock.

e15 and e16 test the distance to xT modulo 256, the first in the kernel before, the second in e13:

```diff
+        spacer = sb(ctx, "spacer", [P, 56])
         wq_hi = sb(r0, "wq_hi", [P, 2, KC, 2 * HD], F32R)
```

> The kernel before with 224 unused bytes ahead of the weight buffers: they start at 108544, a multiple of 256, 128 bytes off from the place of xT modulo 256 (xT_hi at 32896, xT_lo at 49280, both 128 past a multiple of 256). If the distance to xT modulo 256 decides: FFN 1's step 5.55 us, as in e11 at the same distance, and not the 5.44 of distance 0; in all some 5 us less gain than with 96 bytes: 1577 to 1580. If a multiple of 128 decides: as e1, FFN steps 8.16 and 5.44, 1574.2.

Measured: 1580.45, 0.9968 (0.9957 to 0.9979), FFN 1's step 5.55, as in e11 at the same distance of 128 bytes; a multiple of 128 is not the rule.

```profile
L454 PE MATMUL bank_s<-xT_lo,gu_hi 128*128 128x512 f32 x300 | 117.8, 393 | 0.0
```

```diff
         r1 = ExitStack()
+        sb(r1, "spacer", [P, 56])
...
-        ffn_t = [ffn_buffers(0, ("hi", "lo")), ffn_buffers(1, ("hi",), behind=2 * VW + K1 + 3 * Q1 + 4 * L1)]
+        ffn_t = [ffn_buffers(0, ("hi", "lo")), ffn_buffers(1, ("hi",), behind=2 * VW + K1 + 3 * Q1 + 4 * L1 + 64)]
```

> The kernel of e13 with attention 1's buffers 224 bytes higher and FFN 1's 256 bytes higher. By the distance to xT modulo 256: attention 1 stands at 224, where 24 units of its loop took 283.4 us (e4), and FFN 1 at 0 (step 5.44): 4 us faster than e13, 1549 to 1550. If the distance isn't the rule: attention 1 at 285 to 286.5 and FFN 1 at 5.5 or more, no gain.

Measured: 1552.95, 0.9786 (0.9772 to 0.9799), 4.4 faster than e13, with attention 1 at 283.4 and FFN 1 at 5.44. The size came as expected; the absolute figure did not, since e13 stood higher. This kernel beats both, before by 33 us and the changed one by 10.

All that the traces give on the addresses (us; distance is that of a stage's first buffer to `xT_hi`, in bytes modulo 256; 60 units of attention 0 less the half-clock stretches in them, from the P V of unit 1 to that of unit 61; 22 units of attention 1; one step is the median distance of two blocks' first down products):

| distance | kernels | attention 0 | FFN 0 step | attention 1 | FFN 1 step |
|---|---|---|---|---|---|
| 160 | before, e2 | 684.0, 684.6 | 8.38 | 286.6 | 5.60 |
| 224 | e4 (e16 for attention 1) | 683.3 | 8.36 | 283.4 | 5.59 |
| 192 | e3 | 681.2 | 8.28 | 284.2 | 5.52 |
| 128 | e15 (e11 for FFN 1) | 682.5 | 8.33 | 285.8 | 5.55 |
| 96 | e11, attention 1 alone | | | 285.1 | |
| 0 | e1, after | 680.4, 680.1 | 8.16 | 286.5 | 5.44 |

Each distance repeats its numbers wherever it occurs twice, in kernels that otherwise differ (before and e2, e4 and e16, e15 and e11). Distance 0 is best for the products with 512 moving columns of xT, 224 for attention 1. No run moved xT itself, so the place of the buffers modulo 256 fits these numbers as well as their distance to xT does. What in the memory causes it was not tried.

## Why the prediction missed

**The declaration was costed at nothing.** The step that failed is one that is not in the sum at all: the prediction closes with "wrong if the loop bodies, FFNs or start of attention 1 change their lengths", and never priced the three tiles in the diff that move the weights. They are worth 11.5 us in the kernel before (e1) and 7.9 in the changed one (e2): by segments in e1, attention 0's 64 units 3.8 (3.6 of 684.0 for 60), FFN 0 3.7 (176.8 to 173.1), FFN 1 3.6 (152.0 to 148.4). The whole rest of the change is 11.0 (e1 to after) at the new addresses or 14.6 (before to e2) at the old ones, against a forecast of 15.3; e2, at 1571.06, is the kernel that was forecast at 1571.5. That closeness is partly luck: the beginning and the end of attention 1 brought less than their terms, the end of attention 0 gave part of its own back, and e2 happened to meet less of the lower clock than the changed kernel, by the same instructions.

**Beginning, 3.6 forecast, 0 to 1.7 measured** (e5; e14 against e10). As work it is right: e14 reaches the first P V product at 57.81 without a stretch of half clock, e10 at 56.02 with one of 1.7, which is 3.5 at full clock. Of the 2.2 us by which the loop starts later than forecast (52.28 against 50.1), 1.7 are the stretch of half clock. The waits came as named: 2.81 for K's low part (2.4), 2.24 for exps (2.3), 0.54 (0.5); small operations on GpSimd cost 0.20 to 0.21 (0.2), so rival C falls; the array was warm, so rival B falls. The failed step is that the clock term was taken for the two ends alone. The same instructions reach the first P V product at 55.70 in the changed kernel (one stretch), at 56.02 in e10 (one) and at 58.69 in e11 (three), later than the 57.30 of before. Once their clock has risen (at 16 to 19 us), none of the seven profiles with the old beginning has a stretch of half clock ahead of 50 us; ten of the eleven with the new one have one to three, and eight of the eleven, against two of the seven, have one at the loop's first return. That is rival E's mechanism at a tenth of its price. Why the first return is met more often is open.

**End of attention 0, 8.1 forecast, 8.0 in the trace up to the down product, 3.9 net** (e6). Each of its waits was within 0.5. What was missed is behind it: FFN 0's first step is 1.0 longer, and 2.4 went with the clock in attention 1, which the end of attention 0 can reach only through the time at which work arrives.

**End of attention 1, 7.0 forecast at full clock, 3.2 in the trace, 5.0 by the undo** (e7). Its work and its waits were right; the clock was too cheap. The prediction allowed one stretch of 1.7 in each end; this one has three. The time between the two FFNs' down products is 446.2 with none (e14), 447.7 with one (e5) and 450.1 with three (after): the stretches cost 3.9, and the 7.0 less 3.9 is the 3.1 that the trace shows. In the end of attention 0 there was none, so where 3.4 were taken for both ends, one of them had three stretches, 5.1 by count and 3.9 by the distances above. The upper bound for this term was misread too: the windows of [rows 4] show parts of what the kernel before loses in its ends. All of it is six stretches, 10.2 us and not 5.4. Rival A (the clock stays full) is what e10 makes of it, and D is refuted.

## What to carry to other kernels

Before a change is credited or blamed for a time, look whether it moves buffers: compare the mean of an untouched matmul by its form, and run the kernel before with the new addresses. The start address of the weights within 256 bytes was worth as much here as three reordered stretches, and is tuned with a spacer. Where TensorE must wait as long as it did here (2.06 to 3.34 us), try transposes that nobody reads, a little shorter than the wait, and price each bare wait with the half clock that may follow it, in the beginning as well as at the ends. Don't price such a stretch from one profile: what the same instructions lost to the clock differed here by two stretches in the first 50 us.

## What was not expected of the hardware

Where the weight buffers start modulo 256 bytes, with xT left in its place, changes a 128x512 matmul from 396 to 389 ns (before, e1), and its mean spacing in the FFNs from 0.234 to 0.227 us. Forty-eight transposes from a cold start take 8.00 us, and the granted clock is 1.00 from 6.9 us on, while they still run. Lower clock comes in stretches of 1.7 us lost each, and where they fall differs between kernels that are the same up to there (at 37 us in the changed kernel and e10, at 13, 26 and 40 in e11), so gains of 2 us from one profile don't add up to those of another. A GpSimd operation on two columns takes 0.20 us; two normalizations of 128x512 with a scale and a bias per row take ScalarE 1.50 (0.80 each, overlapping), where 0.6 each was assumed from its copies.
